# Row clipping of the shortest query group and the normalisation moved from VectorE to GpSimd, with one-bank score tiles, in a causal attention kernel

## The edit

- GpSimd does the clipping and subtraction for group 0, as six pieces of 128 or 256 columns (`clip`), each after the `scale` of its row; VectorE's `less_max` skips that group. The program order on GpSimd fixes where each piece stands between the masks, and a mask of group 0 waits for the clips of its row.
- GpSimd multiplies the output by the inverse denominators (`normalise`), two passes later, after the first mask of that pass; VectorE still computes the inverses.
- Score tiles of group 0 take one PSUM bank each, and the other tiles two, in a ring of four banks; each slot waits for the slots that last held its banks.
- The schedule's model of VectorE's work leaves out the second step for group 0.
- TensorE's waits for clipped and masked rows count by the new order.

```diff
+SBANKS = 4
...
+        CLIPS = 6
+        pool_clips = {n for n, (u, q, r) in enumerate(tiles) if q == 0}
+        row_done_at = {n: i + 1 for i, n in enumerate(n for n in range(len(tiles)) if n not in pool_clips)}
+        masked_at = {n: QT * u + {0: 11, 1: 16, 2: 12, 3: 4}[q] for n, (u, q, r) in enumerate(tiles) if r == QUAD - 1}
...
-            second = SECOND_WORK + (k0 + kn) // 2 if ends_tile(s) else 0
+            second = SECOND_WORK + (k0 + kn) // 2 if ends_tile(s) and n not in pool_clips else 0
...
+        bank_at, freed_by, held_by, bank = {}, {}, {}, 0
+        for s, (n, k0, kn) in enumerate(slots):
+            width = 1 if tiles[n][1] == 0 else SBANKS // 2
+            bank_at[s] = bank
+            freed_by[s] = max(held_by.get(i, -1) for i in range(bank, bank + width))
+            held_by.update({i: s for i in range(bank, bank + width)})
+            bank = (bank + width) % SBANKS
...
-            for n, (u, q, r) in enumerate(tiles):
-                b, h, t = u // H, u % H, QUAD * q + r
-                if n % QT == 0:
...
+            def clip(u, r, k0, kn):
+                s = slot_of[tile_at[u, 0, r]]
+                row = rows[0][:, r, k0:k0 + kn]
+                pool.wait_ge(scaled, s + 1)
+                nc.gpsimd.tensor_scalar(row, row, 0.0, top[:, s % NTOP:s % NTOP + 1], ALU.max, ALU.subtract).then_inc(clipped, 1)
+
+            def mask(u, q, r, clips=None):
+                t = QUAD * q + r
                 diag = rows[q][:, r, t * P:(t + 1) * P]
-                pool.wait_ge(row_done, n + 1)
+                if q == 0:
+                    pool.wait_ge(clipped, CLIPS * u + clips)
+                else:
+                    pool.wait_ge(row_done, row_done_at[tile_at[u, q, r]])
                 nc.gpsimd.affine_select(out=diag, in_=diag, compare_op=ALU.is_ge, fill=MASKED, base=0,
                                         pattern=[[-1, P]], channel_multiplier=1).then_inc(diag_done, 1)
+
+            def normalise(u):
+                b, h = u // H, u % H
+                pool.wait_ge(inv_done, u + 1)
+                nc.gpsimd.tensor_tensor(v_ctx[b % 2][:, :, h * HD:(h + 1) * HD], o_t[u % 2][:, :, 0:HD],
+                                        inv[:, u % 2, :].unsqueeze(2).to_broadcast([P, QT, HD]), ALU.mult).then_inc(normed, 1)
+
+            for u in range(NU):
...
+                mask(u, 3, 0)
+                if u >= 2:
+                    normalise(u - 2)
+                for r in range(1, QUAD):
+                    mask(u, 3, r)
+                clip(u, 0, 0, P)
+                mask(u, 0, 0, 1)
+                clip(u, 1, 0, 2 * P)
+                mask(u, 0, 1, 2)
+                clip(u, 2, 0, P)
+                mask(u, 2, 0)
+                clip(u, 2, P, 2 * P)
+                mask(u, 0, 2, 4)
+                mask(u, 2, 1)
+                clip(u, 3, 0, 2 * P)
+                mask(u, 2, 2)
+                clip(u, 3, 2 * P, 2 * P)
+                mask(u, 0, 3, 6)
+                mask(u, 2, 3)
+                for r in range(QUAD):
+                    mask(u, 1, r)
+            for u in range(NU - 2, NU):
+                normalise(u)
...
             def less_max(s):
                 n, k0, kn = slots[s]
                 u, q, r = tiles[n]
+                if n in pool_clips:
+                    return
...
-            def normalise(u):
...
-                for u in norm_before.get(s, ()):
-                    normalise(u)
...
-                if s >= 2:
-                    pe.wait_ge(scaled, s - 1)
+                if freed_by[s] >= 0:
+                    pe.wait_ge(scaled, freed_by[s] + 1)
...
-                        last = mm(ps[a:a + QW, 2 * (s % 2) + i, 0:wd], qx[u % 2][:, at:at + QW], kx[u % 2][:, k:k + wd], start=True, stop=True)
+                        last = mm(ps[a:a + QW, bank_at[s] + i, 0:wd], qx[u % 2][:, at:at + QW], kx[u % 2][:, k:k + wd], start=True, stop=True)
...
-                        pe.wait_ge(row_done, n + 1)
+                    if blocks[0][2] == 0 and n in pool_clips:
+                        pe.wait_ge(clipped, CLIPS * (u + 1))
+                    elif blocks[0][2] == 0:
+                        pe.wait_ge(row_done, row_done_at[n])
                     if blocks[-1][2] >= QUAD * q:
-                        pe.wait_ge(diag_done, n + 1)
+                        pe.wait_ge(diag_done, masked_at[n])
```

More of the change, by code:

```diff
@@ L614, in attention @@
         s_psum, scaled = sem("s_psum"), sem("s_scaled")
-        row_done, diag_done = sem("row_done"), sem("diag_done")
+        row_done, diag_done, clipped = sem("row_done"), sem("diag_done"), sem("clipped")
         t_psum, t_read = sem("t_psum"), sem("t_read")
@@ L640, in attention @@
         last_slot = [s - 1 for s in last_slot]
+        CLIPS = 6
+        pool_clips = {n for n, (u, q, r) in enumerate(tiles) if q == 0}
+        row_done_at = {n: i + 1 for i, n in enumerate(n for n in range(len(tiles)) if n not in pool_clips)}
+        masked_at = {n: QT * u + {0: 11, 1: 16, 2: 12, 3: 4}[q] for n, (u, q, r) in enumerate(tiles) if r == QUAD - 1}
+        slot_of = {n: s for s, (n, k0, kn) in enumerate(slots)}
         first_chunk = [next(c for c, x in enumerate(chunks) if x[0] == u) for u in range(NU)]
@@ new lines, in _ @@
+            for u in range(NU):
+                b, h = u // H, u % H
+                if h == 0:
+                    pool.wait_ge(v_in[b % 2], 16 * (b // 2 + 1))
+                if u >= 2:
+                    pool.wait_ge(pv_done, last_chunk[u - 2] + 1)
+                nc.gpsimd.tensor_copy(vx[u % 2][:, :, 0:HD], v_ctx[b % 2][:, :, h * HD:(h + 1) * HD]).then_inc(vx_done, 1)
+                mask(u, 3, 0)
+                if u >= 2:
+                    normalise(u - 2)
[17 more added lines that the diff above has]
+                    mask(u, 1, r)
@@ L868, in scale @@
                 f = f[:, at_k0::-1] if at_k0 == kn - 1 else f[:, at_k0:at_k0 - kn:-1]
-                nc.vector.tensor_tensor_reduce(out=rows[q][:, r, k0:k0 + kn], in0=ps[:, 2 * (s % 2):2 * (s % 2) + 2, :].rearrange("p a b -> p (a b)")[:, 0:kn],
+                nc.vector.tensor_tensor_reduce(out=rows[q][:, r, k0:k0 + kn], in0=ps[:, bank_at[s]:bank_at[s] + -(-kn // G), :].rearrange("p a b -> p (a b)")[:, 0:kn],
                                                in1=f, scale=1.0, scalar=top[:, (s - 1) % NTOP:(s - 1) % NTOP + 1] if k0 else 0.0,
@@ L938, in wait_for_rows @@
                     n = tile_at[u, q, QUAD - 1]
-                    if blocks[0][2] == 0:
-                        pe.wait_ge(row_done, n + 1)
+                    if blocks[0][2] == 0 and n in pool_clips:
+                        pe.wait_ge(clipped, CLIPS * (u + 1))
+                    elif blocks[0][2] == 0:
+                        pe.wait_ge(row_done, row_done_at[n])
                     if blocks[-1][2] >= QUAD * q:
-                        pe.wait_ge(diag_done, n + 1)
+                        pe.wait_ge(diag_done, masked_at[n])
             def transposed(j):
```

## The program it belongs to

```python
R_hat = (1.0 + jnp.exp(vv)) / (1.0 + jnp.exp(vv - wv * R))
scores = jax.nn.relu(jnp.einsum('bhqd,bhkd->bhqk', q, k)) * R_hat[None]
causal = jnp.triu(jnp.ones((n, n), dtype=bool), k=1)
scores = jnp.where(causal[None, None], -jnp.inf, scores)
attn = jax.nn.softmax(scores / np.sqrt(hd), axis=-1)
ctx = jnp.einsum('bhqk,bhkd->bhqd', attn, val)
...
return x + ctx @ Wo + bo + ffn(x)
```

## The kernel as it stood

| what | value |
|---|---|
| median of 3 runs | 3824.33 us (3824.33 to 3826.51) |
| profiled execution's own time | 3819.74 us |
| its span | 3817.9 us |
| PE (TensorE) busy | 3611.7 us (95%) |
| DVE (VectorE) busy | 2769.0 us (73%) |
| ACT (ScalarE) busy | 1655.8 us (43%) |
| POOL (GpSimd) busy | 846.5 us (22%) |
| mean granted TensorE clock | 0.991 |

### Profiler output for the unedited kernel

One profiled execution on the slowest core, in us unless ns is written; L12 is line 12 of the kernel. 1 busy time (PEld: TensorE's weight loads), 2 busy tenths in 40 slices (PEclk: granted clock), 3 DMA queues, 4 the chain that ended last, 5 costly groups with the idle time before them and its releaser, 6 DMA issues. The chain is left out here.

```text
span 3817.9 us, 122938 instructions
## 1 busy us (share of the span) xinstructions
PE 3611.7 (95%) x51200; PEld 2270.9 (59%) x51200; DVE 2769.0 (73%) x5593; ACT 1655.8 (43%) x3138; POOL 846.5 (22%) x1486
## 2 busy tenths in 40 slices
PE   7999999999999999989999999999999999999998
PEld 4555555555555555556666666666666666666666
DVE  4444444444444443279999999999999999999996
ACT  3222222222222222136666655665565555655655
POOL 1333333333333333311111111111111111111110
PEclk9999999999999999989999999999999999999999
DMA  3111100111011000232222222223222223222221
GB/s 104 34 33 33 33 32 29 33 33 33 27 33 33 27 25 28 64 94 66 68 67 69 69 69 80 77 77 91 65 80 75 78 74 90 62 79 80 80 77 39
DMA packets 111304, 223.33 MB, mean 58 GB/s; under 512 B 8160, under 2 KB 85472, under 8 KB 102624
## 3 DMA queue, kind: packets, MB, share of 16 engines
q1 hardware_dynamic: 110816, 216.19, 19.3%
HBM read 165.70 MB, written 50.47 MB: 57 GB/s over the span
## 5 line engine op out<-in xcount | busy, mean ns | idle before, releaser
L807 ACT ACTIVATE probs<-ps_attn 128x512 f32<-128x512 f32 x2176 | 1182.1, 595 | 808.1 <-PE ps_attn L955 806.0
L973 PE MATMUL ps_attn<-probs,vx 128*32 128x128 f32 x17408 | 831.6, 277 | 15.3 <-issue 11.1
L955 PE MATMUL ps_attn<-ident,rows 64*128 64x64 f32 x17408 | 785.5, 230 | 29.0 <-issue 14.7
L878 DVE TENSOR_SCALAR rows<-rows,row_max 128x1664 f32<-128x1664 f32 (+15 forms) x1024 | 801.3, 783 | 0.0
L955 PEld LDWEIGHTS ps_attn<-ident,rows 64*128 64x128 f32 x17408 | 639.9, 139 | 257.0 <-issue 138.9
L800 POOL TENSOR_SCALAR_AFFINE_SELECT rows<-rows 128x128 f32<-128x128 f32 x1024 | 302.2, 295 | 1809.3 <-DVE rows L878 1809.3
L441 DVE TENSOR_TENSOR act<-ps,silu_w 128x512 f32<-128x512 f32 x256 | 175.2, 689 | 641.2 <-POOL silu_w L238 641.2
L973 PEld LDWEIGHTS ps_attn<-probs,vx 128*32 128x32 f32 x17408 | 460.1, 110 | 226.2 <-issue 21.6
L238 POOL TENSOR_TENSOR silu_w<-silu,weightT 128x512 f32<-128x512 f32 x256 | 339.2, 1325 | 1066.1 <-ACT silu L312 1065.3
L869 DVE CUSTOM_DVE_ANT_0 rows<-ps_attn,early 128x640 f32<-128x640 f32 (+7 forms) x512 | 452.0, 883 | 29.4 <-PE ps_attn L932 29.1
L869 DVE CUSTOM_DVE_ANT_0 rows<-ps_attn,factor 128x640 f32<-128x640 f32 (+7 forms) x512 | 452.2, 883 | 16.7 <-PE ps_attn L932 16.4
(11 more groups left out here) (105 smaller groups left out, 2952.6 us busy)
## 6 DMA issues: line engine op xcount, KB each, us to landing
early<-table SPq DMA_DIRECT2D x32, 1024.0 KB, 19.3
factor<-table SPq DMA_DIRECT2D x32, 1024.0 KB, 19.1
q_parts<-early SPq DMA_DIRECT2D x96, 128.0 KB
k_parts<-early SPq DMA_DIRECT2D x96, 128.0 KB
early<-q_parts SPq DMA_DIRECT2D x32, 384.0 KB
early<-k_parts SPq DMA_DIRECT2D x64, 192.0 KB
qx<-q_parts SPq DMA_DIRECT2D x32, 384.0 KB
kx<-k_parts SPq DMA_DIRECT2D x64, 192.0 KB
```

The lines of the kernel that those rows point to most:

```text
L807: nc.scalar.activation(dst, src, func, scale=scale).then_inc(t_read, 1)
L878: nc.vector.tensor_scalar(row, row, 0.0, top[:, s % NTOP:s % NTOP + 1], ALU.max, ALU.subtract).then_inc(row_done, 1)
L955: last[h] = nc.tensor.transpose(bank_of("half", (j, h))[:, at:at + HALF], rows[q][own, r, k * P:(k + 1) * P], ident[own, own])
L973: last = mm(ps[a * QW:(a + 1) * QW, ACC, q * P:(q + 1) * P].rearrange("p (h c) -> p h c", h=2), vx[u % 2][:, k, :], probs_of(c, a), start= ...
```

## Timing with the edit

Run time stayed within half a per cent, down by 0.45%.

The changed kernel takes 3806.13 us (3801.32 to 3812.49) beside 3824.33 us (3819.54 to 3827.92) for the kernel before in the same set of runs: a ratio of 0.9955, 95% interval 0.9943 to 0.9967. It is faster by 18 us (0.5%), clear of the noise, where 75 us were forecast, and the time lies above the range.

What follows compares the result with a forecast made beforehand. VectorE was taken as the attention stage's limit, with TensorE next: of 125 us taken off VectorE, two thirds of TensorE's 112 us wait, 75 us, would come back, so 3824 - 75 = 3749 us, range 3708 to 3795.

Steps and rivals of the forecast that it cites:

- VectorE limits the attention stage: Attention stage, 64 passes of about 33 us: VectorE 99.45% and 97.15% busy, TensorE at 91.36% and 93.91%.
- 125 us of work leave VectorE: Per attention pass: four subtractions (1,528 ns together) and a 421 ns normalisation leave VectorE, 1.95 us, over 64 passes 125 us.
- GpSimd has room, and its rows come in time: GpSimd per pass: 2.5 to 4 us new beside about 5.1 in 33; clipped rows needed about a third into the blocks.
- The feared hold-up between clips and VectorE's subtractions: SBUF rival: VectorE stands still 3 us per pass, loses 192, gains 125 us; about 3890 us; slower given 0.07.
- TensorE waits 112 us for VectorE to free score banks, and two thirds of that come back: TensorE's wait for score banks, 112.0 us, nearly all its idle time, caps the gain; two thirds return, 75 us.
- The one-bank tiles ease the hand-over a little: Score tiles handed between TensorE and VectorE in fixed order: some wait stays, one-bank tiles ease it a little; no size given.

## Review

### Why the prediction missed

**The measured outcome and its main cause.** The change made the kernel faster by 18 us (3824.33 to 3806.13 us) and not by the 75 us forecast, because one line of it, the new model of VectorE's work by which the schedule places TensorE's score work, gave back about 41 us. With the old model and everything else as changed the kernel took 3765.42 us (ratio to before 0.9835, 0.9801 to 0.9869, against 0.9955 for the change): a gain of 59 us, short of the forecast but inside its range. The new model moved six of the 24 score slots of a pass (pieces of up to 1,024 columns of scores) by one block of transposes in TensorE's fixed order. Putting back just two of them, the first slot of group 3's last tile (the longest row) and that of group 0's first tile (the shortest), gave 3758.83 us (0.9822, 0.9803 to 0.9841). In the changed kernel TensorE works through two products with the values and a set of transposes before the first of these, and VectorE is idle for 0.35 us there in a pass without other disturbance; put back, it is not idle at all. From 1700 to 3700 us VectorE's wait for scores is 39.6 us before the change, 84.1 us in the changed kernel and 52.4 us with the two slots put back; TensorE's wait for VectorE is 108.2, 82.7 and 52.0 us.

**VectorE limits the attention stage.** Right: it was 99.45% busy in an early stretch, and with all its subtractions left out the kernel fell to 3725.61 us.

**125 us of work leave VectorE.** Too large. The sum took the mean durations of five instructions, 1.95 us per pass. Instructions of VectorE overlap. Of the kernel before, VectorE at group 0:

```profile
2182.78 0.28 DVE L878 TENSOR_SCALAR rows<-rows,row_max 128x128 f32<-128x128 f32 x1
2182.97 0.55 DVE L869 CUSTOM_DVE_ANT_0 rows<-ps_attn,early 128x384 f32<-128x384 f32 x1
...
2183.45 0.35 DVE L878 TENSOR_SCALAR rows<-rows,row_max 128x256 f32<-128x256 f32 x1
2183.71 0.68 DVE L869 CUSTOM_DVE_ANT_0 rows<-ps_attn,early 128x512 f32<-128x512 f32 x1
```

The subtraction of 128 columns is listed with 0.28 us, but the next instruction starts 0.19 us after it; that of 256 columns with 0.35 us, and the next starts after 0.26. VectorE's busy time, which counts overlapped time once, fell from 2769.0 to 2684.5 us, by 84.5 us. A pass without stalls or the output's extra work shows the same: 32.24 us busy before, 30.89 us after.

**GpSimd has room, and its rows come in time.** Right, though its price was too low: 383.0 us for 384 clips and 619 ns for a normalisation make 6.6 us per pass, where 2.5 to 4 were estimated. With that work left out of the changed kernel it took 3802.44 us (ratio 0.9940, 0.9920 to 0.9960), no different within the interval. TensorE waited for a row that GpSimd had not yet masked once, for 0.3 us (1700 to 3800 us). The feared hold-up between clips and VectorE's subtractions did not come, but it was hardly put to the test either: of VectorE's 768 subtractions three began while a clip still ran, by 0.19 us at most, and took as long as the others. Clips mostly ran beside `scale`, which they did not slow by much: that of 512 columns, always beside a clip, took 684 ns before and 686 after.

**TensorE waits 112 us for VectorE to free score banks, and two thirds of that come back.** This step failed. From 1700 to 3800 us the wait fell from 112.0 to 86.0 us only, and 17 us of new waits for ScalarE came in. The 112 us were also not nearly all of TensorE's idle time, as the forecast had it, but some two thirds: it was busy for 1936.46 of these 2100 us. As a cap they were about right: with all of VectorE's subtractions left out, which takes far more from it, the kernel gains 99 us. What was missing is that the order of TensorE's stream was taken as given, although the diff changes the numbers by which that order is made; the forecast put this part of the change at nothing, and it cost about 41 us. With the two slots put back the gain is 69 us by the medians (3827.55 to 3758.83 us). That this is near to the 75 forecast is in part luck, since with the old model some 42 us come from the one-bank tiles, as the next step shows.

**The one-bank tiles ease the hand-over a little.** Mis-sized. With the old model the move to GpSimd alone, with two banks for every tile, took 3807.41 us (ratio 0.9954, 0.9937 to 0.9971); one bank for group 0's tiles brought it to 3765.42 us (0.9835), so the banks are worth some 42 us and the move by itself some 17 to 20 us. In the kernel with two banks VectorE idles for 0.66 us before group 2's first slot in a pass without other disturbance, with one bank for no time: the freed time of VectorE needs scores that are ready. What the banks would bring without the move was not tried.

What stays open: why the six moves of the new model add up as they do beyond the two that were put back, whether the one-bank tiles bring anything with the new model, and what GpSimd's new work costs once the two slots are put back. The last two were not tried.

### What to carry to other kernels

Where a program's instruction order comes from a cost model, an edit of that model is a change of its own: write out which instructions move, and look in the trace at who stands before them, as two slots of 24 were worth some 47 us here (3806.13 to 3758.83 us). Work taken off the limiting engine pays only where its next input is ready, so count buffers and the hand-over at the place that becomes shorter. Price removed work by the spacing of starts or the engine's busy time, not by the sum of listed durations.

### What the runs showed of the hardware

A clip with a pointer to the maximum took 713 ns on GpSimd for 128 columns and 1140 ns for 256; VectorE's subtraction of 256 columns was listed with 349 ns, so GpSimd is 3.3 times slower at it, and at the two-input normalisation 1.5 times (619 against 421 ns). The Trainium skill, in GPSIMD Engine Reference, Engine selection, calls one-input work on GpSimd roughly line-rate and two-input work about twice as slow as VectorE; the trace differs on the first and is milder on the second, and it decides.

GpSimd's mask, 295 ns on average before, took 332 after. Most still take 0.29 us, but one in a pass now falls into a subtraction of VectorE, because the clip ahead of it ends late. The two engines of the changed kernel there:

```profile
2185.86 1.14 POOL L809 TENSOR_SCALAR rows<-rows,row_max 128x256 f32<-128x256 f32 x1
...
2187.03 0.88 DVE L935 TENSOR_SCALAR rows<-rows,row_max 128x1280 f32<-128x1280 f32 x1
2187.15 0.91 POOL L818 TENSOR_SCALAR_AFFINE_SELECT rows<-rows 128x128 f32<-128x128 f32 x1
```

The mask took 0.91 us and the subtraction its usual 0.88. The Trainium skill, in SBUF — State Buffer, Who interferes with whom, says that the two engines share a pair of ports as an exclusive lock, and that when VectorE works in a mode that uses both of its port pairs, whoever issues first makes the other wait for the whole instruction. The trace agrees, with GpSimd as the one that waits; the other order, a subtraction that waits for a clip, hardly occurs in it (0.19 us of overlap at most), so that no run here shows it.
